# Count matrix: PSUM places of the steps loaded eight at a round's head instead of packed bank numbers

## The chip, the cores and the metric

The kernel runs on one core of a Trainium2 chip. A core has TensorE (PE: matmuls, with the weight-load side PEld), VectorE (DVE), ScalarE (ACT), GpSimd (POOL) and SyncE (SP), each with an instruction stream of its own, synchronised by semaphores, and 16 DMA engines. SBUF holds 128 partitions of working data. PSUM, where matmuls accumulate, has eight banks of 512 fp32 per partition. The metric is the device time of one launch in microseconds, the median of several runs.

## What is computed

Two graph layers on 6250 nodes of 128 features, each followed by a residual sum and a layer norm. The edges (206250) come sorted by destination.

```python
def reference(x, src, dst, edge_type_4, node_type_3, ...):
    edge_index = jnp.stack([src, dst])
    x = _layernorm(x + _L0_gnn_ref(x, node_type_3, edge_index, edge_type_4, ...), axis=-1)
    x = _layernorm(x + _L1_gnn_ref(x, edge_index, ...), axis=-1)
    return x

def _L1_gnn_ref(x, edge_index, eps, W1, b1, g1, be1, W2, b2, g2, be2):
    src, dst = (edge_index[0], edge_index[1])
    agg = jax.ops.segment_sum(x[src], dst, num_segments=N)
    h = (1.0 + eps) * x + agg
    h = jax.nn.relu(_batchnorm(h @ W1 + b1, g1, be1))
    h = jax.nn.relu(_batchnorm(h @ W2 + b2, g2, be2))
    return h + x
```

The first layer is an attention layer over typed nodes and edges (a softmax over the incoming edges of each node). The change concerns the second layer's `segment_sum(x[src], dst)`.

## The kernel before

The program runs in stages, one behind the other: setup and sorting, a plan, the attention layer's rounds (about 490 to 2725 us, gathers on GpSimd beside matmuls), merging and the rest of the first layer (to 3118), the count matrix (3118 to 4028), the product with it (4057 to about 4510), the two dense layers.

**The count matrix.** Nodes are cut into windows of eight destinations. For each window the kernel makes a count matrix: how often source node s sends to destination d. The sum over edges is then a product of that matrix with x. Edges lie in tiles of 128. A step is one pair of an edge tile and a window that it touches; there are 2400 steps (ASTEPS), in rounds of eight (STRIDE), 300 rounds (AROUNDS), and the loop's body has four rounds (u = 0 to 3), so it runs 75 times. In a step TensorE multiplies two one-hot matrices: `low_hot8` (128 edges by the low seven bits of the source) as weights, and `pair_hot` (128 edges by 392 combinations of the source's high part and the destination in the window) as moving data. The product is added to the window's bank in PSUM, which is the window's number modulo 8.

Five engines run loops of their own over this:

- VectorE (lines 1816 to 1830) copies 32 keys a loop iteration (`keyslot`, line 1819), makes one `low_hot8` a round (line 1823) and eight `pair_hot` (line 1827). Both are rings of four rounds, so it waits at each round for the sums of the round four before (`pair_summed`).
- TensorE (lines 1151 to 1160) loads four registers an iteration, one for each round (line 1152, by the helper in line 379). A register holds the eight bank numbers of a round at three bits each. A step takes its own by shift and mask, times 512 (line 1159). Ahead of each four steps it waits for room (`has_room`, line 1157) and for the one-hot tiles (`pairs_hot`, line 1158).
- SyncE (lines 539 to 563) waits until a pair of windows is summed and tells ScalarE (line 542), and stores finished blocks of eight windows (line 546). At the head of its loop it loads and checks eight counts (`load_counts`, line 384).
- ScalarE (lines 832 to 841, by the helper in line 684) copies a pair of banks to SBUF as fp16, then clears the pair. There are 448 pairs.
- GpSimd (lines 672 to 677) loads and checks eight counts an iteration and passes on the cleared pairs as `has_room`.

**The plan.** At 454 to 477 us VectorE turns the windows of all steps into row form: `turned`, 19 partitions by 128 steps (lines 1502 to 1510). It makes the counts for room (`room_t`), keeps the low three bits as the bank, and packs eight banks by seven multiply-adds in fp32 (line 1509). SyncE writes four blocks to DRAM (line 502), since they lie in space that the accumulator `acc` takes next; VectorE clears `acc` when they have landed (lines 1512, 1513). At 3118 us SyncE reads them into one partition of `arena` (line 536), and the other engines start on `plan_moved` reaching 176.

Behind the count matrix VectorE splits x into three bf16 parts in seven pieces (`x1_split`, lines 1836 to 1839), SyncE loads the stored count matrix in 16 groups (line 567), and TensorE multiplies (line 1174). SyncE's second load waits for all seven pieces.

Of the kernel before, what the change touches and what calls it, by code (L numbers as in the profile page):

```python
# [19 lines left out]
I32 = mybir.dt.int32  # L20
ALU = mybir.AluOpType
# [3 lines left out]
P = 128  # L25
# [9 lines left out]
STRIDE = 8  # L35
# [12 lines left out]
class Chain:  # L48
# [5 lines left out]
    def then(self, ins):  # L54
        ins.then_inc(self.sem, 1)
        self.n += 1
        self.eng.wait_ge(self.sem, self.base + self.n)
# [18 lines left out]
def gnn_kernel(nc, x, src, dst, edge_type, node_type, Wk, bk, Wq, bq, Wv, bv, Wa, ba, rel_pri, rel_att,  # L76
# [15 lines left out]
    EC = 7  # L92
# [5 lines left out]
    WC = NB * WIN  # L98
    AG = -(-(NT + NW - 1) // P)
    AROUNDS = 4 * -(-(NT + NW - 1) // (4 * STRIDE))  # L100
    ASTEPS = AROUNDS * STRIDE
    ARING = 4 * STRIDE
    NCHUNK = -(-NT // CHUNK)
    NV = PAIRS * -(-(NW + NCHUNK - 1) // PAIRS)
    AGROUPS = NV // PAIRS
    HALFI = AG * P // 2
# [4 lines left out]
    dram = nc.dram_tensor  # L111
# [9 lines left out]
    adj_d = dram("adj_d", (P, NV * WC), F16).ap()  # L121
    banks_d = dram("banks_d", (AG, P // STRIDE), I32).ap()
    room_d = dram("room_d", (AG, P // 4), I32).ap()
    finished_d = dram("finished_d", (1, NV // 2), I32).ap()
    column_d = dram("column_d", (1, NV), I32).ap()

    with ExitStack() as ctx:
# [10 lines left out]
        psum = ctx.enter_context(nc.psum_tensor("psum", [P, 8 * 512], F32))[:, :]  # L138
# [184 lines left out]
        turned = acc_s[0:AG, 3 * HALFI:3 * HALFI + P].bitcast(I32)  # L323
        turned_f = acc_s[0:AG, 3 * HALFI + P:3 * HALFI + 2 * P]
        room_t = acc_s[0:AG, 3 * HALFI + 2 * P:3 * HALFI + 2 * P + P // 4].bitcast(I32)
        banks_f, banks_t = (acc_s[0:AG, 3 * HALFI + 2 * P + j * P // STRIDE:3 * HALFI + 2 * P + (j + 1) * P // STRIDE] for j in (2, 3))
        banks_t = banks_t.bitcast(I32)
        finished_r = acc_s[0:1, 3 * HALFI + 3 * P:3 * HALFI + 3 * P + NV // 2].bitcast(I32)
# [18 lines left out]
        A2_ = A1 + WC // 2 + STRIDE * P // 2  # L347
        banks_i = arena[0:1, A2_:A2_ + AROUNDS].bitcast(I32)
        room_i = arena[0:1, A2_ + AROUNDS:A2_ + 3 * AROUNDS].bitcast(I32)
        column_i = arena[0:1, A2_ + 3 * AROUNDS:A2_ + 3 * AROUNDS + NV].bitcast(I32)  # L350
        finished_i = arena[0:1, A2_ + 3 * AROUNDS + NV:A2_ + 3 * AROUNDS + NV + NV // 2].bitcast(I32)
        adj_stage = [work[:, ARING * P // 2 + u * STRIDE * WC // 2:ARING * P // 2 + (u + 1) * STRIDE * WC // 2].bitcast(F16)
# [3 lines left out]
        left = [arena[:, u * EC * P:(u + 1) * EC * P] for u in range(2)]  # L356
        assert A2_ + 3 * AROUNDS + 2 * NV <= AR and 2 * EC * P <= 2 * EDGES
        assert ARING * P // 2 + STRIDE * WC <= 2 * STEPS * P + STEPS * ROWW and spare + EDGES <= work.shape[1]
# [19 lines left out]
        def load_regs(engine, row, top):  # L378
            return nc.values_load_multi_w_load_instructions(
                row, engines=(engine,), min_val=0, max_val=top,  # L380
                skip_runtime_bounds_check_because="the schedule is clamped")[1]
# [9 lines left out]
        def _(sp):  # L391
# [108 lines left out]
            sp.wait_ge(sem("counts_hot"), SG + AG + 3)  # L500
            for to, of in ((banks_d, banks_t), (room_d, room_t), (finished_d, finished_r), (column_d, column_r)):
                sp.dma_start(to, of).then_inc(sem("plan_moved"), 16)
# [30 lines left out]
            sp.wait_ge(sem("keys_copied"), 2 * -(-AG // 4))  # L533
            for to, of, n in ((banks_i, banks_d, AROUNDS), (room_i, room_d, 2 * AROUNDS), (finished_i, finished_d, NV // 2),
                              (column_i, column_d, NV)):
                sp.dma_start(to, of.rearrange("a b -> (a b)")[0:n].unsqueeze(0)).then_inc(sem("plan_moved"), 16)
# [338 lines left out]
        def _(pe):  # L875
# [275 lines left out]
            with pe.Fori(0, AROUNDS // 4) as i:  # L1151
                regs = load_regs(PE_, banks_i[:, bass.ds(i * 4, 4)], 8 ** STRIDE - 1)
                for u in range(4):
                    k = 4 * i + u
                    for j in range(STRIDE):
                        if j % 4 == 0:
                            pe.wait_ge(sem("has_room"), 2 * k + j // 4 + 1)
                            pe.wait_ge(sem("pairs_hot"), 2 * k + j // 4 + 2)
                        mm(psum[:, bass.ds((regs[u] >> 3 * j & 7) * 512, WC)], low_hot8[u][:, :, j], pair_hot[u * STRIDE + j],  # L1159
                           start=False, stop=True, skip_group_check=True).then_inc(sem("pair_summed"), 1)  # L1160
# [38 lines left out]
        def _(dve):  # L1199
# [305 lines left out]
            v.tensor_scalar(room_t, room_t, 1, None, ALU.add)  # L1505
            then(v.tensor_copy(turned_f, turned))
            then(v.tensor_copy(banks_f, turned_f[:, STRIDE - 1:P:STRIDE]))
            for j in range(STRIDE - 2, -1, -1):
                then(v.scalar_tensor_tensor(banks_f, banks_f, 8.0, turned_f[:, j:P:STRIDE], ALU.mult, ALU.add))
            then(v.tensor_copy(banks_t, banks_f))  # L1510
            dve.sem_inc(sem("counts_hot"), 1)
# [420 lines left out]
```

## Time and profile before

| | |
|---|---|
| median of 3 runs | 4607.33 us (4601.66 to 4611.26) |
| the profiled execution | 4610.33 us, its span 4608.2 us |
| TensorE busy in the span | 3994.8 us (87%) |
| VectorE, ScalarE, GpSimd busy | 3105.2, 1217.8, 1842.7 us |
| count matrix: matmul of line 1159, 2400 of them | 814.8 us busy, 421 ns mean, overlapping |
| product: matmul of line 1174, 2352 of them | 449.0 us busy in all, 0.19 us each |
| load of a group of the count matrix (5.5 MB) | 16.1 and 15.8 us from issue to landing |

The median is of whole executions. The profiled execution is one of its own: the rows below are times from the start of its span, and its own time is 2.1 us longer than the span. Busy time counts instructions on an engine, and overlapping ones once. The instructions of an engine's sequencer (register arithmetic, branches, semaphore waits) are not busy time: they appear as PEldq, DVEq and so on, or as idle time that ends by "issue". The start of a matmul is recorded, its end is modelled.

### The profile page before, as it was taken

To read this page: it belongs to the slowest core of one execution; us is meant where nothing else is said; L and a number is where in the kernel's file an instruction comes from. 1 tells how busy PE (TensorE), PEld (TensorE's weight loads), DVE (VectorE), ACT (ScalarE), POOL (GpSimd) and SP (SyncE) were. 2 spreads that over 40 slices of the span, in tenths; PEclk is the share of its full clock that TensorE was granted. 3 is DMA by queue.
4 is the path that set the end of the run, shared out by engine and by line. 5 is a ranking of instruction groups with operands and counts; after the bars stand their busy time and mean duration, and the time that the engine had idled before them with its cause. 6 is when DMAs were issued, how large, how long until landed. Compare 5 with 4: busy or idle time off the path is not lost.

```text
span 4608.2 us, 89387 instructions
## 1 busy us (share of the span) xinstructions
PE 3994.8 (87%) x21346; PEld 2345.4 (51%) x21347; DVE 3105.2 (67%) x9605; ACT 1217.8 (26%) x1716; POOL 1842.7 (40%) x1814
## 2 busy tenths in 40 slices
PE   2997799999999999999999973878898989879994
PEld 1775455555555555555555543663333333345552
DVE  2365777777777777777777766678888888833334
ACT  0221111111111111111111110227777777800004
POOL 1102577777777777777777734320000000000000
PEclk9998899999999999999999986558889888889996
DMA  4224233333333333333333310002222222255530
GB/s 84 103 91 133 79 107 104 105 106 104 107 106 105 106 106 106 105 106 106 106 106 106 105 46 17 0 0 82 99 98 98 98 98 98 98 226 210 211 150 28
DMA packets 185199, 465.91 MB, mean 101 GB/s; under 512 B 76173, under 2 KB 106019, under 8 KB 182902
## 3 DMA queue, kind: packets, MB, share of 16 engines
q0 software_dynamic: 82336, 223.26, 16.7%
q1 hardware_dynamic: 89741, 236.67, 13.3%
q10 hardware_dynamic: 12924, 4.23, 0.7%
q14 instruction: 182, 1.49, 0.1%
q8 instruction: 16, 0.26, 0.0%
HBM read 336.36 MB, written 130.12 MB: 101 GB/s over the span
## 4 chain that ended last, share of the span: by engine, by line
PE 77%; DVE 8%; issue 6%; ACT 4%; DMA 2%; SPq 1%; DVEq 1%; POOLq 1%; POOL 0%; ACTq 0%
PE psum L1033 15%; PE psum L985 13%; PE psum L1159 13%; PE psum L1035 13%; PE psum L1174 10%; PE psum L974 3%; ACT work L684 2%; PE psum L921 2%; DVE work L1518 2%; PE psum L1120 1%; DMA arena<-dst_p 1%; PE psum L925 1%; ACT psum L684 1%; PE psum L931 1%; PE psum L932 1%
## 5 line engine op out<-in xcount | busy, mean ns | idle before, releaser
L611 POOL DMA_INDIRECT arena<-kvtab,work x1664 | 1659.0, 997 | 873.5 <-issue 531.5
L684 ACT ACTIVATE work<-psum 128x784 f16<-128x784 f32 (+4 forms) x923 | 690.7, 748 | 827.3 <-PE psum L974 327.4
L1159 PE MATMUL psum<-arena,work 128*128 128x392 f16 x2400 | 814.8, 421 | 96.3 <-POOLq L676 34.1
L1033 PE MATMUL psum<-work 128*128 128x136 f32 x3360 | 829.4, 329 | 12.3 <-issue 9.2
L1035 PE MATMUL psum<-work 128*32 128x145 f32 x3360 | 743.4, 304 | 0.0
L1544 DVE TENSOR_TENSOR acc<-psum,acc 128x136 f32 x1680 | 491.8, 293 | 340.4 <-PE psum L1033 326.9
L985 PE MATMUL psum<-Qsplit,work 128*128 x5028 | 620.2, 237 | 64.5 <-issue 57.2
L1033 PEld LDWEIGHTS psum<-work 128*128 128x128 f32 x3360 | 522.7, 196 | 295.9 <-issue 276.2
L1159 PEld LDWEIGHTS psum<-arena,work 128*128 128x128 f16 x2400 | 344.5, 144 | 566.8 <-issue 566.8
L1827 DVE TENSOR_SCALAR arena<-arena,keyslot 128x392 f16<-128x392 f16 x2400 | 580.4, 316 | 0.0
L985 PEld LDWEIGHTS psum<-Qsplit,work 128*128 128x128 bf16 x5028 | 453.1, 100 | 244.1 <-issue 126.5
L769 ACT ACTIVATE work<-psum 128x128 f32<-128x128 f32 x104 | 28.9, 278 | 1640.7 <-PE psum L1055 1640.7
L1518 DVE TENSOR_TENSOR work<-iota_f,work 128x512 f32<-128x512 f32 x420 | 288.5, 688 | 158.6 <-PE psum L1033 158.5
L684 ACT ACTIVATE psum<-arena 128x784 f32<-128x784 f16 x452 | 374.3, 829 | 14.2
L1853 DVE TENSOR_TENSOR acc<-psum,acc 128x8 f32 x896 | 149.0, 166 | 327.7 <-PE psum L1174 105.0
L1559 DVE TENSOR_TENSOR work<-arena,psum 128x512 f32<-128x512 f32 x416 | 282.3, 684 | 122.6 <-PE psum L985 118.1
L1035 PEld LDWEIGHTS psum<-work 128*32 128x32 f32 x3360 | 233.0, 109 | 228.5 <-issue 15.2
L1823 DVE TENSOR_TENSOR work<-arena 128x1024 f16<-128x1024 f16 x300 | 207.6, 692 | 112.4 <-PE psum L1159 107.7
L1620 DVE TENSOR_TENSOR work<-arena,work 128x512 f32<-128x512 f32 x416 | 274.3, 679 | 0.0
L1565 DVE TENSOR_REDUCE work<-work 128x32 f32<-128x512 f32 x416 | 272.7, 676 | 0.0
L1174 PE MATMUL psum<-work,Qsplit 128*128 128x448 f16 x1176 | 225.2, 354 | 28.6 <-DMA work<-adj_d 28.6
L1174 PE MATMUL psum<-arena,Qsplit 128*128 128x448 f16 x1176 | 223.8, 352 | 0.0
(323 smaller groups left out, 2945.6 us busy)
## 6 DMA issues: line engine op xcount, KB each, us to landing
adj_d<-work SPq DMA_DIRECT2D x112, 784.0 KB, 3.3
work<-adj_d SPq DMA_DIRECT2D x8, 5488.0 KB, 16.1
arena<-adj_d SPq DMA_DIRECT2D x8, 5488.0 KB, 15.8
arena<-kvtab,work POOLq DMA_INDIRECT x1664
kvtab<-work SPq DMA_DIRECT2D x49, 512.0 KB, 2.6
work<-reset_d SPq DMA_DIRECT2D x104, 64.0 KB
work<-rec_d SPq DMA_DIRECT2D x105, 56.0 KB
rec_d<-work SPq DMA_DIRECT2D x13, 448.0 KB, 5.0
```

The source lines that it names most:

```text
L611: return pool.indirect_dma_start(to, None, table, bass.IndirectOffsetOnAxis(ap=idx, axis=0))
L684: return act.activation(to, of, ACT.Copy, **kw)
L985: last = mm(bank[Q_BANK[q]][:, j * P:(j + 1) * P], hotT[:, t * P:(t + 1) * P], Qsplit[:, bass.ds(regs[t] * (3 * P) + part * P, P)], start= ...
L1033: mm(bank[5 + t % RING // 2][:, t % 2 * 256:t % 2 * 256 + SUMW], hot_step((u + 1) % 2, t), rows3[:, t, 0:SUMW], start=True, stop=True).the ...
L1035: last = mm(bank[7][0:2 * STEPS, u % 2 * 256:u % 2 * 256 + ROWW], ends[:, t * 2 * STEPS:(t + 1) * 2 * STEPS], rows3[:, t, :], start=(t == ...
L1159: mm(psum[:, bass.ds((regs[u] >> 3 * j & 7) * 512, WC)], low_hot8[u][:, :, j], pair_hot[u * STRIDE + j], start=False, stop=True, skip_grou ...
L1174: last = mm(o, x1s[:, (hi * 3 + part_) * P:(hi * 3 + part_ + 1) * P], a3[:, :, hi * WIN:(hi + 1) * WIN], start=(hi == 0 and part_ == 0), s ...
L1518: v.tensor_tensor(hot[:, (par * STEPS + 4 * q) * P:(par * STEPS + 4 * q + 4) * P] .rearrange("e (t n) -> e t n", n=P), iota_f.unsqueeze(1) ...
L1544: v.tensor_tensor(a, bank[5 + t % RING // 2][:, t % 2 * 256:t % 2 * 256 + SUMW], a, ALU.add).then_inc(sem("acc_done"), 1)
L1559: v.tensor_tensor(pr[q % 2].rearrange("e (t c) -> e t c", c=P), kv3[:, 4 * q:4 * q + 4, 0:P], bank[Q_BANK[q]].rearrange("e (t c) -> e t c" ...
L1620: v.tensor_tensor(rows3[:, tt, 0:P].rearrange("e t (h d) -> e t h d", d=DK), kv3[:, tt, P:2 * P].rearrange("e t (h d) -> e t h d", d=DK), ...
L1827: last = v.tensor_scalar(pair_hot[q], iota_w, keyslot[:, q:q + 1], None, ALU.is_equal)
```

## The change

The plan no longer packs. The low three bits of a step's window, shifted left by nine, are the step's place in PSUM in fp32 elements (bank number times 512), and all 19 x 128 of them are written and read back as `region_d` and `region_i`: 2400 numbers for 300. TensorE loads eight registers at each round's head, and a step's register is the place itself. `room_i`, `column_i` and `finished_i` move behind the larger `region_i` in `arena`.

```diff
-            for to, of in ((banks_d, banks_t), (room_d, room_t), (finished_d, finished_r), (column_d, column_r)):
+            for to, of in ((region_d, turned), (room_d, room_t), (finished_d, finished_r), (column_d, column_r)):
                 sp.dma_start(to, of).then_inc(sem("plan_moved"), 16)
...
-            for to, of, n in ((banks_i, banks_d, AROUNDS), (room_i, room_d, 2 * AROUNDS), (finished_i, finished_d, NV // 2),
+            for to, of, n in ((region_i, region_d, ASTEPS), (room_i, room_d, 2 * AROUNDS), (finished_i, finished_d, NV // 2),
                               (column_i, column_d, NV)):
...
             with pe.Fori(0, AROUNDS // 4) as i:
-                regs = load_regs(PE_, banks_i[:, bass.ds(i * 4, 4)], 8 ** STRIDE - 1)
                 for u in range(4):
                     k = 4 * i + u
+                    regs = load_regs(PE_, region_i[:, bass.ds(k * STRIDE, STRIDE)], 7 * 512)
                     for j in range(STRIDE):
                         if j % 4 == 0:
                             pe.wait_ge(sem("has_room"), 2 * k + j // 4 + 1)
                             pe.wait_ge(sem("pairs_hot"), 2 * k + j // 4 + 2)
-                        mm(psum[:, bass.ds((regs[u] >> 3 * j & 7) * 512, WC)], low_hot8[u][:, :, j], pair_hot[u * STRIDE + j],
+                        mm(psum[:, bass.ds(regs[j], WC)], low_hot8[u][:, :, j], pair_hot[u * STRIDE + j],
                            start=False, stop=True, skip_group_check=True).then_inc(sem("pair_summed"), 1)
...
             then(v.tensor_scalar(turned, turned, 7, None, ALU.bitwise_and))
             v.tensor_scalar(room_t, room_t, 1, None, ALU.add)
-            then(v.tensor_copy(turned_f, turned))
-            then(v.tensor_copy(banks_f, turned_f[:, STRIDE - 1:P:STRIDE]))
-            for j in range(STRIDE - 2, -1, -1):
-                then(v.scalar_tensor_tensor(banks_f, banks_f, 8.0, turned_f[:, j:P:STRIDE], ALU.mult, ALU.add))
-            then(v.tensor_copy(banks_t, banks_f))
+            then(v.tensor_scalar(turned, turned, 9, None, ALU.logical_shift_left))
             dve.sem_inc(sem("counts_hot"), 1)
```

TensorE at the boundary of the first round and the second, in the loop's body. Before, where ISA is the addition to the address and REGISTER_ALU the shift, the mask or a wait:

```order
L1159 REGISTER_ALU x2
L1159 ISA
L1159 MATMUL psum<-arena,work 128x392
L1157 ISA
L1158 REGISTER_ALU
L1159 REGISTER_ALU
L1159 ISA
L1159 MATMUL psum<-arena,work 128x392
L1159 REGISTER_ALU x2
L1159 ISA
L1159 MATMUL psum<-arena,work 128x392
```

The same place in the changed kernel, whose line numbers are three lower there:

```order
L1156 ISA
L1156 MATMUL psum<-arena,work 128x392
L376 ISA
L376 TENSOR_LOAD arena
L1154 ISA
L1155 REGISTER_ALU
L1156 ISA
L1156 MATMUL psum<-arena,work 128x392
L1156 ISA
L1156 MATMUL psum<-arena,work 128x392
```

The register operations of the steps (15 a round) are gone; an address calculation and a load stand at the head of rounds two to four, and the load at the loop's head stays.

VectorE in the plan, before:

```order
L1503 TENSOR_SCALAR acc<-acc 19x32
L1504 TENSOR_SCALAR acc<-acc 19x128
L1505 TENSOR_SCALAR acc<-acc 19x32
L1506 CAST acc<-acc 19x128
L1507 COPY acc<-acc 19x16
L1509 SCALAR_TENSOR_TENSOR acc<-acc 19x16 x7
L1510 CAST acc<-acc 19x16
L1513 MEMSET acc 128x6664
```

and in the changed kernel:

```order
L1500 TENSOR_SCALAR acc<-acc 19x32
L1501 TENSOR_SCALAR acc<-acc 19x128
L1502 TENSOR_SCALAR acc<-acc 19x32
L1503 TENSOR_SCALAR acc<-acc 19x128
L1506 MEMSET acc 128x6664
```

Ten instructions have become one, the shift. VectorE's loop of the count stage stands as it was.

## Rows read from the trace of the kernel before

**Rows 1.** Busy us (instructions) of the count stage, granted clock, DMA share, GB/s.

```profile
3123.50:4028.00 904.50, 814.47 (x2400) 344.41 (x2400) 781.61 (x2771) 716.24 (x884) 0.00 (x0) 0.89 0.24 98
```

**Rows 2.** Waits, 3125 to 4028: waiting engine, releaser, total us, times, longest.

```profile
PEld psum L1159 <- issue: 559.5, 2396, 1.8
ACT work L684 <- SPq L542: 174.7, 234, 4.7
DVE work L1823 <- PE psum L1159: 107.7, 227, 1.6
PE psum L1159 <- POOLq L676: 34.1, 33, 1.6
```

**Rows 3.** Timeline, weight loads of TensorE: start us, length us, what, idle before.

```profile
3506.51 0.14 PEld L1159 LDWEIGHTS psum<-arena,work 128*128 128x128 f16 x1 [0.17 <-issue]
3506.93 0.14 PEld L1159 LDWEIGHTS psum<-arena,work 128*128 128x128 f16 x1 [0.28 <-issue]
3507.25 0.14 PEld L1159 LDWEIGHTS psum<-arena,work 128*128 128x128 f16 x1 [0.17 <-issue]
...
3507.89 0.14 PEld L1159 LDWEIGHTS psum<-arena,work 128*128 128x128 f16 x1 [0.17 <-issue]
3509.19 0.14 PEld L1159 LDWEIGHTS psum<-arena,work 128*128 128x128 f16 x1 [1.16 <-issue]
```

**Rows 4.** Stretch of the count stage at the low granted clock, line 1159 alone.

```profile
3124.50:3128.00 3.50, 3.50 (x11) 1.44 (x10) 0.50 0.02 5
```

**Rows 5.** Line 1159: operation, count, ns min/median/max, first and last start.

```profile
L1159 PEldq ALU_OP  x4500: 36/36/41, 3123.3 to 4027.7; - x196
L1159 PEldq FUSED_REGOPS  x2400: 46/46/51, 3123.4 to 4027.8; - x185
```

**Rows 6.** Timeline, weight loads of the attention stage's line 985.

```profile
1513.41 3.06 PEld L985 LDWEIGHTS psum<-Qsplit,work 128*128 128x128 bf16 x24 [0.69 <-issue]
```

**Rows 7.** Register loads by engine and source: count, duration ns min/median/max.

```profile
L379 PEldq TENSOR_LOAD <-blks x209: 331/843/886, 476.5 to 2706.9; - x105
...
L379 DVEq TENSOR_LOAD <-arena x112: 594/597/628, 4086.5 to 4522.0; - x112
...
L379 PEldq TENSOR_LOAD <-work x6: 1111/3101/3121, 2781.7 to 2840.4; - x6
```

**Rows 8.** Timeline of VectorE at the start of the count stage.

```profile
3119.02 0.18 DVE L1819 COPY keyslot<-arena 128x32 f32 x1 [3.45 <-DVEq L1815]
...
3121.91 0.68 DVE L1823 TENSOR_TENSOR work<-arena 128x1024 f16<-128x1024 f16 x1
...
3124.36 0.68 DVE L1823 TENSOR_TENSOR work<-arena 128x1024 f16<-128x1024 f16 x1
...
3129.49 0.18 DVE L1819 COPY keyslot<-arena 128x32 f32 x1
```

**Rows 9.** Timeline of ScalarE in the count stage.

```profile
3501.03 0.81 ACT L684 ACTIVATE work<-psum 128x784 f16<-128x784 f32 x1
...
3502.64 0.81 ACT L684 ACTIVATE work<-psum 128x784 f16<-128x784 f32 x1
...
3506.66 0.82 ACT L684 ACTIVATE work<-psum 128x784 f16<-128x784 f32 x1 [0.34 <-SPq L542]
...
3509.70 0.82 ACT L684 ACTIVATE work<-psum 128x784 f16<-128x784 f32 x1 [1.36 <-SPq L542]
```

**Rows 10.** Timeline of VectorE where the plan is packed.

```profile
474.19 0.21 DVE L1506 CAST acc<-acc 19x128 f32<-19x128 int32 x1
...
476.24 0.16 DVE L1510 CAST acc<-acc 19x16 int32<-19x16 f32 x1
```

**Rows 11.** Timeline behind the count stage, VectorE and TensorE.

```profile
4017.74 1.07 DVE L1836 CAST Qsplit<-X 128x896 bf16<-128x896 f32 x1
...
4047.29 1.09 DVE L1839 TENSOR_TENSOR Qsplit<-arena,Qsplit 128x896 bf16<-128x896 f32 x1
...
4056.93 1.28 PE L1174 MATMUL psum<-work,Qsplit 128*128 128x448 f16 x3 [28.61 <-DMA work<-adj_d]
```

More of the change, by code:

```diff
@@ L121, in gnn_kernel @@
     adj_d = dram("adj_d", (P, NV * WC), F16).ap()
-    banks_d = dram("banks_d", (AG, P // STRIDE), I32).ap()
+    region_d = dram("region_d", (AG, P), I32).ap()
     room_d = dram("room_d", (AG, P // 4), I32).ap()
@@ L323, in gnn_kernel @@
         turned = acc_s[0:AG, 3 * HALFI:3 * HALFI + P].bitcast(I32)
-        turned_f = acc_s[0:AG, 3 * HALFI + P:3 * HALFI + 2 * P]
         room_t = acc_s[0:AG, 3 * HALFI + 2 * P:3 * HALFI + 2 * P + P // 4].bitcast(I32)
-        banks_f, banks_t = (acc_s[0:AG, 3 * HALFI + 2 * P + j * P // STRIDE:3 * HALFI + 2 * P + (j + 1) * P // STRIDE] for j in (2, 3))
-        banks_t = banks_t.bitcast(I32)
         finished_r = acc_s[0:1, 3 * HALFI + 3 * P:3 * HALFI + 3 * P + NV // 2].bitcast(I32)
@@ L347, in gnn_kernel @@
         A2_ = A1 + WC // 2 + STRIDE * P // 2
[L348 to L351, printed above, removed]
+        region_i = arena[0:1, A2_:A2_ + ASTEPS].bitcast(I32)
+        room_i = arena[0:1, A2_ + ASTEPS:A2_ + ASTEPS + 2 * AROUNDS].bitcast(I32)
+        A4_ = A2_ + ASTEPS + 2 * AROUNDS
+        column_i, finished_i = arena[0:1, A4_:A4_ + NV].bitcast(I32), arena[0:1, A4_ + NV:A4_ + NV + NV // 2].bitcast(I32)
         adj_stage = [work[:, ARING * P // 2 + u * STRIDE * WC // 2:ARING * P // 2 + (u + 1) * STRIDE * WC // 2].bitcast(F16)
@@ L356, in gnn_kernel @@
         left = [arena[:, u * EC * P:(u + 1) * EC * P] for u in range(2)]
-        assert A2_ + 3 * AROUNDS + 2 * NV <= AR and 2 * EC * P <= 2 * EDGES
+        assert A4_ + 2 * NV <= AR and 2 * EC * P <= 2 * EDGES
         assert ARING * P // 2 + STRIDE * WC <= 2 * STEPS * P + STEPS * ROWW and spare + EDGES <= work.shape[1]
```

## The prediction

> **What bounds the kernel now.** I read the busy times of the stage that the change touches first, then who waits for whom in it. The shares over the whole span say little, since the stages differ. The stage that builds the count matrix lasts 904.5 us (3123.5 to 4028), a fifth of the program. In it TensorE counts as busy 814 us, VectorE 782, ScalarE 716, so three engines are close to full [rows 1]. The waits decide. VectorE waits 227 times for TensorE, 107.7 us in all. ScalarE waits 174.7 us for SyncE's signal that a window is summed. TensorE waits 34.1 us for GpSimd's signal of free windows. The weight-load side idles 559.5 us on "issue": it waited for nothing the profile shows [rows 2]. So TensorE paces the others, and what paces TensorE is its own instruction stream.
>
> The spacing of the weight loads shows how. Inside a group of four steps they start every 0.32 us, at a group's boundary 0.42, at the loop's boundary 1.30 [rows 3]. A loop iteration (four rounds, 32 steps) is 24 x 0.32 + 7 x 0.42 + 1.30 = 11.92 us, times 75 = 894 us. This leaves 10 us of the 904.5 for real stalls. The moving data is not the limit: in a stretch of 3.5 us with the granted clock at 0.50 (the 1.2 GHz level) stand eleven matmuls, 0.32 us each, as fast as anywhere [rows 4].
>
> **What a step's register work costs.** The line of the matmul records 4500 ALU_OP and 2400 FUSED_REGOPS for 2400 matmuls [rows 5]. That is 15 ALU_OPs a round: a shift and a mask for each step, the shift missing in the first. The attention stage has the same pattern without them: one FUSED_REGOPS before each matmul (line 985 takes its address from a register). There 24 steps take 3.06 us, 0.127 each [rows 6]. The difference of 0.19 us for two ALU_OPs makes 0.096 each, of which only 36 ns are recorded; the rest is issue. FUSED_REGOPS is the addition of the register to the PSUM address, and it stays, as the order of TensorE shows.
>
> **The change, TensorE.** Gone: 4500 x 0.096 = 432 us of issue. Added: 225 loads of registers, and four more registers in each of the 75 that exist. The price of a load: TensorE's from blks are 331 ns (4 registers) and 843 (12), so 64 ns a register, 0.59 us for eight; VectorE's loads of eight from the same arena take 597 [rows 7]. I take 0.59. The upper bound is TensorE's loads of 13 registers from work, up to 3.12 us, 0.24 a register, 1.9 us for eight [rows 7]. I take the low end because source (arena, one partition) and count agree with VectorE's row. A gain is excluded: eight registers can't take less than the 331 ns that four take.
> The new iteration: 24 x 0.127 = 3.05. Four half-round boundaries of 0.23 (a step and one wait instruction, 0.10) = 0.9. The loop's boundary: 1.30 - 0.10 + 0.26 = 1.46. Three round boundaries with wait, index arithmetic and load: 0.42 - 0.19 + 0.59 + 0.25 = 1.07 each, 3.2. Sum 8.6 us, and at most 9.8 if these three cost as much as the loop's boundary. Times 75: 645 to 735 us.
>
> The Trainium skill ("Runtime: NRT & Kernel Launch", section Instruction fetch mechanics) puts a register load at about 200 ns a register. By that a load of eight would be 1.6 us, an iteration 8.6 + 4 x 1.0 = 12.7 us and the kernel about 45 us slower than now. The 64 ns that the rows give speak against it here, the loads from work do not.
>
> **What is late next: VectorE.** Each round it makes one tile of low keys (line 1823) and eight of window keys (line 1827). At the stage's start, where TensorE is not yet in its way, it shows its own pace: rounds start 2.45 us apart (3121.91, 3124.36), and one loop iteration takes 10.47 us (keyslot copy 3119.02 to 3129.49) [rows 8]. The change touches nothing in this loop. 75 x 10.47 = 785 us. TensorE at 8.6 fits under that. It also fits nearly with the clock at the low level throughout: 32 x 0.327 (392 columns at 1.2 GHz) = 10.46. So VectorE becomes the bound. It starts at 3119.02 as now, ends near 3904.3, and TensorE's last matmul follows within about 1 us, near 3905.3, where its last step now starts at 4027.8 [rows 5] and ends near 4028.3. Gain 123 us. TensorE's late first step (3123.53) is covered, since VectorE may run four rounds ahead and later has no lead to lose.
>
> **ScalarE, GpSimd, SyncE** drain, clear and announce the PSUM windows. ScalarE's pair of windows takes 1.60 us (3501.03 to 3502.64) [rows 9], times 448 pairs is 718 us: under 785, but close. SyncE stops signalling while it loads and checks eight counts at its loop's head. ScalarE's rows show such a gap: 3.04 us between two pairs, 1.36 of it idle (3506.66 to 3509.70) [rows 9]. GpSimd runs the same load_counts of eight once an iteration; I put it at 3.0 too. These gaps hit harder at a faster pace. TensorE can catch up after a stall (8.6 against 10.47 an iteration) and VectorE stalls only when it is four rounds ahead. So most are absorbed. I allow 10 us, as much as all stalls cost now; the bounds are 0 and the ring case below.
>
> **Before and behind the loop.** The plan: two conversions, a copy and seven packing steps on 19 partitions go, 474.19 to 476.40, and one shift of 19x128 comes, priced as the copy of that size (0.21) [rows 10]. VectorE's chain leads straight into SyncE's four writes and the 5.6 us memset of acc behind them, so nothing covers it: -2 us. The written block has 512 B a partition for 64; the chain there ends with the landing of the last of four writes, column_d, and this one is the first, so I cost it at 0 (bounds 0 and +1). The read of 9.6 KB before the loop delays TensorE's start only, which is covered.
> Behind the loop ScalarE's remaining windows, the last store, the adjacency load and the first matmul of the next stage (4056.93) hang on TensorE's end [rows 11]. VectorE's split of x1 (4017.74 to 4048.4, 30.6 us) [rows 11] now begins 10 us before TensorE's end; it will begin with it. The next stage starts 28.6 us after that end and needs only the first of seven parts. Its second adjacency load waits for the last part (+30.6) and lands 16 us later, at +47; it is needed when the first group's 147 matmuls of 0.19 us are through, at +28.6 + 28 = +56.6 (both durations stand in the table of the profile). Covered by 10 us.
>
> **Sum.** The profiled run took 4610.3 us, 3.0 above the median of 4607.3. 4610.3 - 123 - 2 + 10 = 4495; set against the median, 4492 to 4493.
>
> **Rivals.**
> Ring of windows decides. Eight PSUM windows are four pairs, so a lap is 21.4 steps. TensorE's own pair 1.45 (5.36 steps at 0.27), ScalarE 1.65, waiting for a group of four up to 0.8 make 3.9 to 4.0 a lap, 6.0 an iteration (1.5 laps). If every count load of GpSimd (3.0 an iteration) and SyncE (0.75 x 3.04 = 2.3) falls on that chain: 11.3 us, 848 in all, gain 57 + 2, time 4551. For: ScalarE at 91% of the new stage, 33 waits for room today. Against: all blocks would have to hit. The part-way case (4505 to 4551) belongs here.
> TensorE gains less than the issue arithmetic says: weight load (0.14) and moving data (0.16 at 2.4 GHz) one after the other, 0.31 a step. An iteration would be 9.8 plus loads not overlapped, 3 us: no gain beyond 0 to 10 us, 4600 to 4610. Against: at the low clock 0.14 + 0.33 would exceed the 0.32 seen [rows 4].
> Register loads are dear: the one that ends slower. At 1.9 us each the iteration is 8.6 + 4 x 1.3 = 13.8, 1037 us, +132, time 4740. It decides from 8.6 + 4a = 12.06 on, a load of 1.45 us.
> The work moves nothing: the shift or mask stays. The order of TensorE excludes it.
>
> **How the numbers follow.** Forecast 0.66, ring (with the part-way case) 0.22, gain of a part only 0.06, dear loads 0.04, other 0.02. The range: from the full 125 us gain and a few us of scatter, 4475, to the ring's price, 4555; about 0.85 lies inside. Faster by over 0.2% (9 us, about what a measurement of this kernel tells from no change) 0.93, within 0.2% 0.03, slower 0.04.
>
> **What would show it.** Right: weight loads every 0.13 to 0.17 us in bursts of four between waits for VectorE; VectorE's loop at 10.47 us with hardly a wait for TensorE; TensorE's stage near 782 us; TENSOR_LOAD x300 near 590 ns; ScalarE's wait for SyncE down from 175 to some 70 us. Ring: TensorE's waits for GpSimd grow past 60 us and VectorE still waits for TensorE. Dear loads: TENSOR_LOAD over 1.4 us. The forecast fails most simply if VectorE slows when TensorE and ScalarE read and write faster beside it: 1% of its 785 is 8 us.

## The result and the profile after

| | before | after |
|---|---|---|
| median of 4 runs, same chip | 4609.28 us (4601.66 to 4611.26) | 4466.5 us (4464.48 to 4467.36) |
| ratio, 95% interval | | 0.9693 (0.9676 to 0.9709) |
| the profiled execution | 4610.33 us, span 4608.2 | 4464.48 us, span 4462.7 |
| count stage: VectorE's first key copy to TensorE's last weight load | 3119.02 to 4027.93, 908.9 us | 3093.06 to 3881.46, 788.4 us |
| from there to the next stage's first matmul | 29.0 us | 30.0 us |

The change gains 142.8 us, 3.1%. The forecast was 4493 (4475 to 4555): the sign was right, the time lies 8.5 us below the range. Of the 145.9 us between the two profiled executions the count stage holds 120.5. Another 26.0 us lie ahead of it, in stages that the change hardly touches: the count stage now starts at 3093.06.

The page of the changed kernel, busy times and the instruction queue (packets, MB, share of 16 engines):

```profile
PE 3667.1 (82%) x21346; PEld 2306.2 (52%) x21347; DVE 3088.8 (69%) x9596; ACT 1203.9 (27%) x1716; POOL 1841.3 (41%) x1814
...
q14 instruction: 57, 0.47, 0.0%
```

The waits in its count stage, 3110 to 3900 (waiting engine, releaser, total us, times, longest), which answer to [rows 2]:

```profile
PEld psum L1156 <- issue: 441.7, 533, 2.6
PE psum L1156 <- DVE arena L1820: 188.9, 220, 2.1
PE psum L1156 <- POOLq L673: 73.6, 66, 2.3
ACT work L681 <- SPq L539: 65.3, 82, 1.4
DVE work L1816 <- PE psum L1156: 18.0, 72, 0.3
```

The roles have changed. VectorE waited 107.7 us for TensorE and now waits 18.0. TensorE now waits 188.9 us for VectorE. ScalarE's wait for SyncE went from 174.7 to 65.3.

The sequencer's rows of the matmul's line, beside [rows 5]:

```profile
L1156 PEldq FUSED_REGOPS  x2400: 37/37/37, 3098.0 to 3881.3; - x185
L1156 PEld LDWEIGHTS psum<-arena,work x2400: 140/143/170, 3098.1 to 3881.5; 128*128 128x128 f16 x185
L1156 PE MATMUL psum<-arena,work x2400: 328/329/547, 3098.1 to 3881.6; 128*128 128x392 f16 x185
```

The register loads, beside [rows 7]:

```profile
L376 PEldq TENSOR_LOAD <-arena x300: 588/593/1750, 3095.4 to 3877.3; - x150
```

The 4500 ALU_OPs are gone, and 300 loads of eight registers take 593 ns each in the middle. The weight loads now come in bursts of four, with the load of registers in every second gap (timeline of the weight-load side, beside [rows 3]):

```profile
3400.02 0.54 PEld L1156 LDWEIGHTS psum<-arena,work 128*128 128x128 f16 x4 [0.39 <-issue]
3401.55 0.54 PEld L1156 LDWEIGHTS psum<-arena,work 128*128 128x128 f16 x4 [0.99 <-issue]
3402.47 0.54 PEld L1156 LDWEIGHTS psum<-arena,work 128*128 128x128 f16 x4 [0.39 <-issue]
3404.00 0.54 PEld L1156 LDWEIGHTS psum<-arena,work 128*128 128x128 f16 x4 [0.99 <-issue]
```

VectorE at the stage's start, which answers to [rows 8]:

```profile
3093.06 0.18 DVE L1812 COPY keyslot<-arena 128x32 f32 x1 [3.09 <-DVEq L1808]
...
3103.54 0.18 DVE L1812 COPY keyslot<-arena 128x32 f32 x1
```

10.48 us an iteration, and it holds this to the end: 788.4 us are 75 x 10.47 plus 3.

The attention stage shows the gain that nobody planned. The waits of before and of after between 500 and 2680 us, the one row in which they differ most (before, then after):

```profile
DVE work L1559 <- PE psum L985: 117.9, 120, 3.5
```

```profile
DVE work L1552 <- PE psum L982: 29.4, 79, 0.8
```

The instruction queue of before, between 1000 and 1500 us:

```profile
q14 instruction: 30, 0.25, 0.2%
```

In the changed kernel the queue has no line in that stretch. Over the whole program it moved 182 packets before and moves 57 now, of about 8.2 KB each. The difference, 125, is five for each of the 25 times that VectorE's attention loop goes back to its start.

That return is where the time goes. The loop's branch and the first instruction behind it, one return before and one after (operation, count, ns, first and last start in us):

```profile
L1548 DVEq COMPARE_BRANCH  x1: 63/63/63, 1002.6 to 1002.6; - x1
L1548 DVEq MOVE  x1: 36/36/36, 1005.8 to 1005.8; - x1
```

```profile
L1541 DVEq COMPARE_BRANCH  x1: 56/56/56, 996.7 to 996.7; - x1
L1541 DVEq MOVE  x1: 36/36/36, 996.9 to 996.9; - x1
```

From one start to the other it is 2.9 us in the median of the 25 returns before, and 0.25 after. The 3.5 us waits, which the row above puts down to TensorE, end behind this gap (in the return shown at 1007.24), and in the changed kernel the same instruction waits 0.8 us at most. So they were waits for code and not for TensorE. Not all of the 2.7 us is lost, since other waits shrink by it: VectorE's waits for the sums of TensorE's line 1033 (1030 in the changed kernel) are 312.4 us before and 359.6 after. From TensorE's first load of block numbers to its last, the attention stage takes 2230.4 us before and 2206.0 after, 24.4 less.

### The profile page after: what moved, and what is told of

Read it like the earlier page. It is cut to its first block, busy times and chain, and to the rows that moved or that the text cites. A ratio compares the mean times of both kernels' runs of the same rounds, so it can differ in the third digit from the quotient of the medians.

```text
span 4462.7 us, 85328 instructions
## 1 busy us (share of the span) xinstructions
PE 3667.1 (82%) x21346; PEld 2306.2 (52%) x21347; DVE 3088.8 (69%) x9596; ACT 1203.9 (27%) x1716; POOL 1841.3 (41%) x1814
## 4 chain that ended last, share of the span: by engine, by line
PE 70%; DVE 19%; issue 5%; DMA 2%; ACT 2%; DVEq 1%; SPq 1%; POOL 0%; POOLq 0%; ACTq 0%
PE psum L1030 15%; PE psum L982 13%; PE psum L1032 13%; PE psum L1171 10%; DVE arena L1820 9%; DVE work L1816 3%; PE psum L971 3%; PE psum L1156 3%; PE psum L918 2%; DVE work L1511 2%; PE psum L1117 1%; DMA arena<-dst_p 1%; PE psum L922 1%; PE psum L928 1%; PE psum L929 1%
## 5 line engine op out<-in xcount | busy, mean ns | idle before, releaser
L1156 PE MATMUL psum<-arena,work 128*128 128x392 f16 x2400 | 511.7, 346 | 278.7 <-DVE arena L1820 188.9
L982 PE MATMUL psum<-Qsplit,work 128*128 x5028 | 607.2, 234 | 66.1 <-issue 57.7
L982 PEld LDWEIGHTS psum<-Qsplit,work 128*128 128x128 bf16 x5028 | 444.1, 99 | 240.1 <-issue 125.8
L1156 PEld LDWEIGHTS psum<-arena,work 128*128 128x128 f16 x2400 | 319.9, 144 | 470.5 <-issue 452.4
```

The source lines that it names most:

```text
L982: last = mm(bank[Q_BANK[q]][:, j * P:(j + 1) * P], hotT[:, t * P:(t + 1) * P], Qsplit[:, bass.ds(regs[t] * (3 * P) + part * P, P)], start= ...
L1156: mm(psum[:, bass.ds(regs[j], WC)], low_hot8[u][:, :, j], pair_hot[u * STRIDE + j], start=False, stop=True, skip_group_check=True).then_in ...
```

## The experiments

Two questions: where do the 26 us ahead of the count stage come from, and is VectorE what bounds the count stage now, with how much room on the other engines? For the first, VectorE is the suspect: the plan has nine VectorE instructions fewer (ten gone, one new), so its attention loop begins at its 422nd instruction instead of the 431st (places as counted in the program; the runs show only their differences).

### Nine idle instructions in the place of the packing

```diff
             then(v.tensor_scalar(turned, turned, 9, None, ALU.logical_shift_left))
+            for _ in range(9):
+                then(v.memset(chunk_last, 0))
             dve.sem_inc(sem("counts_hot"), 1)
```

> The changed kernel with nine idle clears of a dead 128x1 tile on VectorE put where the packing stood, so that VectorE's attention loop starts again at its 431st instruction instead of its 422nd. Theory A (VectorE's loop lies otherwise in instruction memory, and the code is fetched anew in each of 26 iterations): the attention stage takes 24 to 26 us more, the instruction queue moves about 1 MB more again (some 180 packets for 57), total 4466.5 + 25 + 2 = about 4493 us. Theory B (the 25 us come from something else: TensorE's shorter code, the DMAs of the plan, chance): 4468 to 4469 us, 57 packets.

Measured: 4492.05 us (4487.4 to 4492.5), against before 0.9738 (0.9722 to 0.9755). The attention stage takes 2233.3 us again, the count stage 788.4 as in the changed kernel. The queue's row and the wait's:

```profile
q14 instruction: 182, 1.49, 0.1%
```

```profile
DVE work L1554 <- PE psum L982: 118.8, 121, 3.5
```

So nine idle instructions at one place of VectorE's program cost 25.6 us, of which their own execution is about 1.

### The same nine behind the attention loop

```diff
+            for _ in range(9):
+                then(v.memset(chunk_last, 0))
             dve.wait_ge(sem("pairs_gathered"), 16 * 2 * AG)
```

> The changed kernel with the same nine clears behind the attention loop, ahead of the keys of the count stage: the length of the program is as in the run with the nine ahead, the place of the loop is not. Theory A: about 4468 us (nine clears of 0.2 us), attention stage as in the changed kernel, 57 packets on the instruction queue. If the total length of VectorE's code is what counts, 4493 us as in the run with the nine ahead.

Measured: 4466.7 us (4464.46 to 4468.53), 57 packets, attention stage 2209.4 us. For the attention stage the program's length doesn't matter, the loop's place does.

### The kernel before with its loop at the other place

```diff
-            for g in range(AG):
-                last = v.tensor_scalar(wide[:, g:g + 1], tile_f[:, g:g + 1], -1.0, float(g * P), ALU.mult, ALU.add)
-            then(last)
+            then(v.tensor_tensor(wide, itw[:, 0:AG * P:P], tile_f, ALU.subtract))
...
-            then(v.tensor_scalar(wide, wide, pcol, None, ALU.add))
+            then(v.tensor_scalar(wide, wide, pcol, float(HALFI), ALU.add, ALU.add))
...
             then(v.tensor_copy(banks_t, banks_f))
+            for _ in range(9):
+                then(v.memset(chunk_last, 0))
```

> The kernel before, packing and TensorE's masks kept; in the plan 19 small subtractions of VectorE become one over a strided row (18 instructions fewer, 1.2 us), and nine idle clears bring the loop to its 422nd instruction as in the changed kernel. Theory A: the attention stage loses 25 us, total 4609 - 25 + 1 = about 4585 us, instruction queue about 57 packets. Theory B: 4608 to 4610 us, 182 packets.

Measured: 4586.96 us (4581.5 to 4588.59), ratio 0.9944 (0.9927 to 0.996), 57 packets. The attention stage takes 2206.7 us, the count stage 909.1 as before. The runs of the kernel before beside it had a median of 4611.96, so the 24 us can be had without the change.

### 64 and 128 idle instructions

The same edit as the first, with 64 and with 128 clears in place of nine.

> The changed kernel with 64 idle clears of VectorE where the packing stood (about 0.2 us each, 13 us); the attention loop starts at instruction 486 instead of 422. Theory C (code comes in blocks of 8.2 KB, three are held, the loop of 361 instructions fits only if it starts near a block's beginning, in some 24 of 128 places): the loop fetches again in each iteration, instruction queue 170 packets or more, total 4466.5 + 13 + 25 = about 4505 us. Theory D (only the place at 431 and its neighbours are bad): 57 packets, 4480 us.

> The same with 128 idle clears (about 26 us); the loop starts at 550. Theory C with blocks of 128 instructions: the place in the block is that of the changed kernel, so no fetching in the loop, 57 to 60 packets, attention stage 2206 to 2209 us, total 4466.5 + 26 = 4493 us. If blocks have another length: fetching again, 180 packets, 4517 us.

Measured: 4500.87 us (4495.03 to 4503.82) with 64, 4480.34 us (4478.28 to 4485.46) with 128. More instructions took less time. The clears turned out cheaper than put down; their rows in the two traces:

```profile
475.45 7.94 DVE L1505 MEMSET chunk_last<- 128x1 int32 x64
```

```profile
475.27 15.93 DVE L1505 MEMSET chunk_last<- 128x1 int32 x128
```

That is 0.124 us each for 0.2. The instruction queue, 64 first, then 128:

```profile
q14 instruction: 148, 1.21, 0.1%
```

```profile
q14 instruction: 58, 0.48, 0.0%
```

The attention stage takes 2233.1 us with 64 and 2205.8 with 128. The place repeats with 128 instructions. One loop iteration has 361 instructions in VectorE's records, and three blocks of 128 are 384. Starts at 404 (the last run below), 422 and 550 (422 + 128) are good, at 431 and 486 bad. Three held blocks fit all five: a loop of 361 lies in three only if it starts within the first 24 places of a block. That three are held is concluded from these places, not read from a record.

By themselves the five places would also fit two held blocks of 256, in which the loop lies if it starts within the first 152 places. What decides is a second loop of VectorE, that of the product stage (8 iterations, 367 instructions each in the records). With 64, 148 packets moved where 170 or more were expected, because this loop doesn't fetch there. The queue between this loop's first branch and its last, in the changed kernel and with 128:

```profile
q14 instruction: 35, 0.29, 0.2%
```

```profile
q14 instruction: 35, 0.29, 0.2%
```

That is five for each of seven returns. In the kernel before it is 35 as well (there the loop starts nine places later), and with 64 the queue has no line there. So the loop fetches at its place in the changed kernel and 128 further on, and not 64 further on. The good places in a row are then fewer than 128, where two blocks of 256 would give 512 - 367 + 1 = 146. Three blocks of 128 give 18 and fit. In this stage the fetches cost nothing that can be seen: from the first branch to the last it is 389.3 us in the changed kernel and 389.0 with 64. Why a return fetches five blocks is not shown.

### ANDs in half of TensorE's steps

```diff
-                        mm(psum[:, bass.ds(regs[j], WC)], low_hot8[u][:, :, j], pair_hot[u * STRIDE + j],
+                        mm(psum[:, bass.ds(regs[j] & 3584 if j % 2 else regs[j], WC)], low_hot8[u][:, :, j], pair_hot[u * STRIDE + j],
```

> The changed kernel with an AND of the register (with 3584, which changes nothing) in every second step of TensorE: 16 register instructions an iteration, 1200 in all, 115 us of issue at 0.096. Theory A (VectorE's 10.47 us an iteration is the bound and TensorE has slack, 8.4 to 8.6 + 1.5 = 10.0 us): 4466.5 us, at most 5 more. Theory B (TensorE's issue still sets the time): +115 us, 4582 us.

Measured: 4494.43 us (4492.42 to 4496.1), 28 us over the changed kernel: neither. The waits of its count stage, 3110 to 3900:

```profile
PE psum L1156 <- DVE arena L1820: 119.6, 131, 2.2
PE psum L1156 <- POOLq L673: 100.9, 87, 2.4
PE psum L1156 <- issue: 62.0, 65, 2.0
```

TensorE still waits 119.6 us for VectorE, but its waits for room have grown from 73.6 to 100.9. VectorE's iteration is 10.76 us in the mean, for 10.48, which makes 21 of the 28 us; the rest is at the end, where TensorE's last step starts 9.5 us behind VectorE's last window tile, for 3.2. The arithmetic of TensorE's pace (8.4 to 10.0) left out that its waits for windows do not shrink as its own work grows. Its pace of 10.0 with 1.3 us of waits for room an iteration (100.9 / 75) is over 10.47. This is read from the waits; no run takes the waits for room away.

### ANDs in all steps

```diff
-                        mm(psum[:, bass.ds(regs[j], WC)], low_hot8[u][:, :, j], pair_hot[u * STRIDE + j],
+                        mm(psum[:, bass.ds(regs[j] & 3584, WC)], low_hot8[u][:, :, j], pair_hot[u * STRIDE + j],
```

> The changed kernel with the AND in every step of TensorE: 32 register instructions an iteration. TensorE's own pace (8.4 us by the shortest intervals of the changed kernel) + 32 x 0.096 = 11.5 us an iteration, over VectorE's 10.47. With half the ANDs VectorE's iteration was 10.76 and TensorE waited 100.9 us for room. Theory A (TensorE's issue is again the bound, stalls for room come on top): stage 863 to 930 us, total 4545 to 4610. Theory B (each AND costs in proportion, as from 0 to 16: +28 us per 16): 4522 us.

Measured: 4590.07 us (4582.69 to 4594.57). The count stage takes 913.0 us, its start is as in the changed kernel. The first 16 ANDs cost 28 us, the second 16 cost 96. The second lies between the full issue price (1200 x 0.096 = 115 us) and nothing. TensorE sets the pace again, by its issue and its waits for room; VectorE waits for it 115.4 us. The waits of the whole stage, 3099 to 4010:

```profile
PE psum L1156 <- POOLq L673: 152.2, 131, 6.5
DVE work L1816 <- PE psum L1156: 115.4, 241, 2.2
PE psum L1156 <- issue: 100.4, 119, 1.7
PE psum L1156 <- DVE arena L1820: 48.1, 40, 2.1
```

Both runs confirm the price of a register operation. Between the starts of two weight loads inside a group, the median is 0.115 us in the changed kernel, 0.208 with one AND in the step, and 0.318 in the kernel before with two operations: 0.093 for the first, 0.110 for the second.

One register operation a step in place of nearly two, with the loads at each round's head, gives the count stage of before (908.9). With one in every second step (816.4 us) 92 of the 120 us gained remain. Loading registers per round is worth something only when most of the arithmetic goes.

### Half of VectorE's window tiles, in the kernel before and after

The edit as it stands in the changed kernel; in the kernel before the matmul's second operand is changed in the same way. Four of the eight tiles of a round are left out and TensorE multiplies each of the others twice, so the counts are wrong and only the time says something.

```diff
                     for j in range(STRIDE):
                         q = u * STRIDE + j
-                        last = v.tensor_scalar(pair_hot[q], iota_w, keyslot[:, q:q + 1], None, ALU.is_equal)
+                        if j % 2:
+                            last = v.tensor_scalar(pair_hot[q], iota_w, keyslot[:, q:q + 1], None, ALU.is_equal)
...
-                        mm(psum[:, bass.ds(regs[j], WC)], low_hot8[u][:, :, j], pair_hot[u * STRIDE + j],
+                        mm(psum[:, bass.ds(regs[j], WC)], low_hot8[u][:, :, j], pair_hot[u * STRIDE + (j | 1)],
```

> The kernel before with half of VectorE's window tiles left out in the count stage (four of eight a round; TensorE multiplies each of the made ones twice, so the counts are wrong). VectorE's own iteration falls from 10.47 to about 6.8 us. Theory A (TensorE's issue is the bound before the change): same time, 4609 to 4612 us. Theory B (VectorE and TensorE hold each other up): faster by 10 us or more.

> The changed kernel with half of VectorE's window tiles left out in the same way. Theory A (VectorE is the bound after the change): faster, down to the next limit, which is ScalarE's 448 x 1.60 = 718 us or TensorE's 75 x 8.4 = 630 with its waits for room: stage 725 to 765 for 788, total 4405 to 4445 us. Theory B (the ring of PSUM windows already sets the pace): no change beyond 5 us, 4462 to 4467 us.

Measured: before 4611.8 us (4602.82 to 4615.41), ratio 0.9996 (0.9987 to 1.0006), so no change. The changed kernel 4426.13 us (4424.89 to 4427.49), 40.4 us faster. Before the change VectorE was not the bound, after it it is. The waits of the second kernel's count stage, of 747.1 us:

```profile
DVE work L1816 <- PE psum L1156: 226.0, 284, 3.3
PE psum L1156 <- POOLq L673: 153.5, 155, 6.4
...
ACT work L681 <- SPq L539: 33.2, 44, 4.6
```

ScalarE has 33.2 us of waiting left. Its 448 pairs at 1.60 us make 717, so 747 is close to its floor, and TensorE waits 153.5 us for the windows that it clears. By these waits ScalarE's draining is the next limit; no run makes it faster.

### The keys copied in halves, two rounds ahead

```diff
+            then(v.tensor_copy(keyslot[:, 0:ARING // 2], win_key[:, 0:ARING // 2]))
             with dve.Fori(0, AROUNDS // 4) as i:
-                link.enter(i, 1)
-                dve.wait_ge(sem("pairs_hot"), 8 * i + 1)
-                then(v.tensor_copy(keyslot, win_key[:, bass.ds(i * ARING, ARING)]))
+                link.enter(i, 2)
...
                                     .to_broadcast([P, P, STRIDE]), ALU.is_equal)
+                    if u == 0:
+                        link.reach()
+                        dve.wait_ge(sem("pairs_hot"), 8 * i + 1)
+                        link.mark(v.tensor_copy(keyslot[:, ARING // 2:], win_key[:, bass.ds(i * ARING + ARING // 2, ARING // 2)]))
+                    if u == 2:
+                        link.reach()
+                        dve.wait_ge(sem("pairs_hot"), 8 * i + 5)
+                        link.mark(v.tensor_copy(keyslot[:, 0:ARING // 2], win_key[:, bass.ds(i * ARING + ARING, ARING // 2)]))
```

> The changed kernel with VectorE's copy of 32 keys at the iteration's head cut into two of 16, each made two rounds ahead of use, so that VectorE no longer waits for its own end (an iteration's fourth round takes 3.11 us for 2.45). If VectorE is the bound and the waits for room stay hidden: iteration 10.0 to 10.1 us, 30 us less, 4436 us. If the ring of windows takes over: between 4445 and 4466 us, with TensorE's waits for room above 100 us.

Measured: 4425.78 us (4421.34 to 4428.99), ratio to before 0.9589 (0.9573 to 0.9605), 40.7 us faster than the changed kernel, where 30 were expected. VectorE's timeline:

```profile
3299.66 0.40 DVE L1824 COPY keyslot<-arena 128x16 f32 x1
3299.74 2.17 DVE L1827 TENSOR_SCALAR arena<-arena,keyslot 128x392 f16<-128x392 f16 x8
...
3309.62 0.41 DVE L1824 COPY keyslot<-arena 128x16 f32 x1
```

An iteration is 9.96 us here, 10.05 in the mean of the stage, for 10.48. A copy now takes 0.08 us of VectorE's time (3299.66 to 3299.74) and nothing waits for it. VectorE is busy in every moment of the stage, and ScalarE in 696.0 of 744 us (busy us and instructions of TensorE, its weight loads, VectorE, ScalarE and GpSimd, then clock, DMA share, GB/s):

```profile
3100.00:3844.00 744.00, 482.77 (x2396) 325.46 (x2394) 743.97 (x2833) 696.00 (x881) 0.00 (x0) 0.99 0.29 118
```

The stage takes 751.2 us for 788.4. These 37 us are the whole gain: the two profiled executions lie 35.5 apart, and the 40.7 between the medians holds a few us of scatter. TensorE's waits for room rose from 81.3 to 121.2 us over the whole stage, and stayed hidden behind VectorE, which never waits.

### Both plans together

The last kernel with the plan's 19 subtractions made one as above, without idle instructions.

> The kernel with the keys copied in halves, and in the plan 19 small subtractions of VectorE made one (18 instructions, 1.2 us less); the attention loop starts at 404. If that is still within the same good places (422 is good, 431 is not, theory C leaves 24 in a row): 4424 us, faster than all. If 404 lies before the block's beginning: 4425.8 - 1 + 25 = 4450 us and 180 packets.

Measured: 4427.93 us (4427.49 to 4429.47), 57 packets, attention stage 2207.7 us. The loop's start at 404 is good; the 1.2 us can't be seen beside the scatter, and the expected 4424 was not reached. The kernel with the halves alone is as fast, and both beat the kernel before by 3.9 to 4.1%.

## Why the prediction was right and wrong

**TensorE's issue bounds the count stage before: right.** Half of VectorE's work left out changed nothing there. One AND in every step brought the old length of the stage back (913.0 us for 908.9).

**The prices on TensorE: right.** Forecast 0.59 us for a load of eight registers, measured 0.593. Forecast 0.127 us for a step with one FUSED_REGOPS. In a burst four weight loads take 0.54 us, of which the last is 0.14, so they start 0.13 apart in the mean. The first starts lie 0.115 apart, and that is the issue price; the last is later (0.165), at the spacing of the matmuls. The Trainium skill ("Runtime: NRT & Kernel Launch", section Instruction fetch mechanics) has 200 ns a register, for loads from HBM. These loads come from SBUF, and the trace has 74 ns a register with everything in it (593 / 8), so the rival of dear loads falls.

**VectorE is next, at 10.47 us an iteration: right.** 75 iterations took what was read from the first: the stage shrank by 120.5 us, with 123 forecast for no stalls and 113 with the allowance. The allowance of 10 us was 7 too large. Nearly all stalls were hidden: TensorE's waits for room grew from 34.1 to 73.6 us, and VectorE's for TensorE fell to 18.0 all the same.

**The ring of windows: wrong as a bound here, right as the next one.** Its sign (waits for room over 60 us) came, the other half of it (VectorE still waiting for TensorE) did not. It shows where TensorE gets slower, with 16 ANDs (28 us), or VectorE faster, with half its tiles (153.5 us of waits for room).

**Serial weight load and moving data: wrong.** The four matmuls of the burst at 3400.02 start 0.22, 0.17 and 0.17 us apart, at a granted clock of 0.99 in the stage; one after the other would be 0.31. So inside a burst the matmul sets the spacing and no longer the issue (0.115), which the sum's 0.127 a step did not have. That this is the moving data is seen at the two levels of the clock: the usual distance inside a burst is 0.166 us at the high level (2.4 GHz) and 0.327 at the low one. The gaps between bursts covered it.

**The plan: right in direction.** The first write is issued at 475.14 for 476.54, 1.4 us earlier, and the memset of acc begins at 479.85 for 480.74, 0.9 earlier. The first write to the memset is 4.71 us for 4.20, so the larger write cost about 0.5 us, within its bounds. The shorter chain itself gained 2.0: this execution came to the plan's last kept instruction (line 1502) 0.6 us later than the one before.

```profile
475.14 0.25 SPq L499 DMA_DIRECT2D region_d<-acc  x1
...
476.11 0.25 SPq L499 DMA_DIRECT2D column_d<-acc  x1
...
479.85 5.61 DVE L1506 MEMSET acc<- 128x6664 f32 x1 [4.85 <-issue]
```

**Behind the loop: right.** 30.0 us to the next stage for 29.0, and from there to the span's end 551.2 for 551.3, so the later split of x stayed covered.

**The step that failed.** "Before and behind the loop. The plan: two conversions, a copy and seven packing steps on 19 partitions go", costed at -2 us. It priced the removed VectorE instructions by what they take where they stand. It left out that they also stand ahead of a loop, and that their removal moves that loop in instruction memory. This moved the attention stage by 24.4 us, and the range ended at "the full 125 us gain and a few us". With that term, and the stalls as they came out, the sum would be 4493 - 24 - 7 = 4462, against 4466.5 measured. The 4.5 left are mostly the choice of execution: the forecast took off 3.0 us because the profiled run of before was above its median, and the profiled run of after is 2.0 below its own. The page of before had the hint: 182 packets on the instruction queue for loops that run 26 and 75 times, and in the attention stage 30 of them in 500 us, five in each iteration of 85 us. Whether removing nine instructions would help could not be read from it; a careful range would have had some 25 us more on the low side. On the high side this term has nothing, since the loop fetched in every iteration already. That the term went the way of the forecast was luck.

## What to carry to other kernels

Where an engine idles on "issue" with short gaps between equal instructions, divide the gap among the register instructions of its sequencer: here each cost 0.096 us, and taking two of three away made another engine the bound. Look next at what that engine can do alone, at a moment when it isn't held up; it gave the stage's new length within 0.4%. Before trusting a comparison of a few tenths of a per cent, look at the instruction queue, and at the time from a loop's branch to its first instruction: code added or removed ahead of a loop can move it by more than the edit itself, so a change should be timed with idle instructions that keep the loop's place, or the place be chosen.

## What the runs showed of the hardware

- **Code is fetched in blocks, and a loop's place decides.** Five packets of 8.2 KB at each return of VectorE's attention loop went with 2.9 us from the branch to the next instruction, for 0.25 without, and cost about 1 us an iteration (24.4 us in 26). Places that differ by 128 instructions behave alike: 422, 404 and 550 without fetching, 431 and 486 with, and the loop of the product stage fetches at its place and 128 further on, not 64 further on. The Trainium skill ("Runtime: NRT & Kernel Launch", section Instruction fetch mechanics) says that a taken branch out of what is held stalls for a fetch, which these runs bear out, and that 512 instructions are held for most engines in blocks of 256. The attention loop's five places agree with that too, but the loop of 367 in the product stage does not; the measurement decides, and it fits three blocks of 128.
- **The same fetches can cost nothing.** In the product stage they took 2.8 us from branch to next instruction, and seven iterations were 389.3 us with them and 389.0 without, for VectorE is not what that stage waits for.
- **TensorE's clock was higher when it did less.** In the count stage before, the granted clock was 0.89, with 203 us of it at the low level (1.2 GHz). After, it was 0.99, with 21 us at the low level, although TensorE's busy time fell from 814 to 512 us:

```profile
3098.00:3882.00 784.00, 511.66 (x2400) 319.85 (x2400) 754.92 (x2762) 701.86 (x884) 0.00 (x0) 0.99 0.28 113
```

  Before, each iteration ended with a pause of 1.3 us between weight loads of 0.32 us spacing; after, bursts of four alternate with gaps of 0.4 and 1.0 us. With ANDs in all steps (0.207 us spacing, pauses of 1.2 us a round) it was 0.95. What the clock answers to was not tried, and no run shows what it is worth here: after the change VectorE was the bound.
- **A copy that nothing waits for costs almost nothing.** The copy of 16 keys took 0.08 us of VectorE's time; with a wait for the engine's own end ahead of it and behind it, the copy of 32 cost 0.66 (a round of 3.11 us for 2.45).
